# A normalised binary convolution: statistics of the first pair on VectorE from half loads, half-row signs, and new instruction orders on all engines

## The chip, the cores and the metric

One core of a Trainium2 chip runs the kernel. The metric is the device time of one execution in microseconds. The engines named are TensorE (PE), VectorE (DVE), ScalarE (ACT), GpSimd (POOL) and SyncE (SP), which issues the transfers.

## The reference

The input x has 64 images of 128 channels of 56 x 56. Cut to what is computed (the straight-through terms cancel in the forward pass):

```python
g = x.reshape(64, 32, 4, 56, 56)                     # groups of 4 channels
m, s = mean(g, axis=(2, 3, 4)), var(g, axis=(2, 3, 4))
v = ((g - m) / sqrt(s + 1e-5)).reshape(x.shape)
out = conv3x3(sign(v), mean(abs(w)) * sign(w))       # padding 1, 128 -> 128 channels
inv = gamma / sqrt(bn_var + 1e-5)
return x + (out * inv + (beta - bn_mean * inv) + v)
```

## The kernel before, in words

Images go in 32 pairs (n = 0 to 31, P = 32). One convolution computes both images of a pair: their signs are packed into one number, s1 * 3072 + s0, in a padded tile pk, and each of seven chunks of 8 rows (448 columns) takes nine matmuls. The sum of the second image is rounded out of the accumulator into bot (FP16) by ScalarE (`second`), and matmuls with a scaled negative identity (`take_out`) leave that of the first in PSUM. The chunks form two groups, 0 to 3 and 4 to 6; the last pair has four smaller ones.

Per pair the steps are these, with the line of the instruction:

- SyncE loads the two images (`load`, L174) into one of six buffers xt and stores them (`store_first`, `store_second`, L179 and L183). Its order is fixed: stores of two pairs, then loads of two pairs. A load waits for the store that frees its buffer, and what stands behind it waits too.
- ScalarE computes mean and sum of squares of the first image (`mean` L314, `squares` L319); VectorE does the second by seven bn_stats (`pieces` L462) and an aggregate (`channel_tuples` L468).
- GpSimd spreads the channel sums (`spread_out` L281), TensorE adds them over groups (`sum_group` L371), VectorE turns them into mean and variance (`group_mean` L477).
- ScalarE takes signs against the group mean (`sign` L326), one instruction for an image. VectorE packs them in two halves of 28 rows (`pack` L484).
- GpSimd makes scale and bias (`parameters` L256 to L263) and applies them to x in place (`scale` L273), two halves an image. The last of the four waits until the next pair's first pack is done.
- TensorE convolves (`sums` L384) and takes out (L393). VectorE adds the result to x (`finish_first` L492 from PSUM, `finish_second` L500 from bot).

Each engine executes its own list in order. All orders are written out by hand as loops over n. VectorE's order in iteration n is group_mean(n+1), pieces(n+2), channel_tuples(n+2), finish_first and finish_second of (n-1, 1), pack(n+1, 0), finish_first and finish_second of (n, 0), pack(n+1, 1). ScalarE's is second(n, 0), squares(n+2), mean(n+3), second(n, 1), the two signs of n+2. TensorE's is chunk 0, sum_group(n+1), chunk 1, take_out(n-1, 1), chunks 2 to 4, take_out(n, 0), chunks 5 and 6. GpSimd's is parameters(n), the four scales of n, spread_out(n+2). A chunk may start only when finish_first of the pair before has emptied its bank.

Before the pairs start, ScalarE takes signs and absolute sum of the weights, TensorE transposes the signs, and VectorE scales them into wT (`weights`, L441).

## Time and profile before

| | us |
|---|---|
| median of 3 runs | 517.06 |
| lowest and highest | 516.23, 517.08 |
| the profiled execution, as timed | 516.31 |
| its span, first to last instruction | 514.6 |

| engine | busy us | share | instructions |
|---|---|---|---|
| TensorE, matmuls | 480.8 | 93% | 2313 |
| VectorE | 479.9 | 93% | 537 |
| ScalarE | 462.6 | 90% | 262 |
| GpSimd | 357.9 | 70% | 338 |

The transfers moved 206.54 MB at a mean of 401 GB/s over the span. Busy shares are means over the whole span, so they do not say which resource a given stretch waits for. The rows further below are taken from single stretches; a row begins with its start in us from the first instruction, then its length.

### The profile page before, as it was taken

The page shows a single profiled execution, that of the slowest core. Times are in us where ns is not written, and L with a number is a line of the kernel's source. Part 1 is how long each engine was busy: PE and PEld are TensorE (multiplying, and loading weights), DVE is VectorE, ACT ScalarE, POOL GpSimd, SP SyncE. Part 2 cuts the span into 40 slices and gives each one's busy share as a digit, 9 for nine tenths or more (in the row PEclk, how much of TensorE's full clock was granted, in tenths as well). Part 3 has the DMA queues.
Part 4 walks back from the last instruction along what each step waited for, and adds up shares of the span by engine and source line. Part 5 has one row for each costly group of instructions (what it writes and reads, how often), then busy time and mean ns, then how long its engine had stood idle before and what let it go on. Part 6 is the DMA issues. An engine that isn't in the chain of part 4 may idle for free.

```text
span 514.6 us, 6639 instructions
## 1 busy us (share of the span) xinstructions
PE 480.8 (93%) x2313; PEld 405.6 (79%) x2313; DVE 479.9 (93%) x537; ACT 462.6 (90%) x262; POOL 357.9 (70%) x338
## 2 busy tenths in 40 slices
PE   0079999999999999999999999999999999999995
PEld 0078888888888888888888888888878888887884
DVE  1668999999999999999999999999999999999876
ACT  4899999999999999999999999999899898989721
POOL 1157767678767677887767778776767876666882
PEclk9999999999999999999999999999999999999999
DMA  8999895999999999999999999999999999996678
GB/s 293 427 427 397 321 426 225 391 404 430 428 428 427 432 428 422 429 426 430 426 430 426 428 426 432 427 431 425 426 420 432 428 427 428 430 427 283 251 325 332
DMA packets 20336, 206.54 MB, mean 401 GB/s; under 512 B 2768, under 2 KB 3024, under 8 KB 4432
## 3 DMA queue, kind: packets, MB, share of 16 engines
q1 hardware_dynamic: 19728, 206.12, 95.3%
q8 instruction: 19, 0.31, 0.2%
q10 hardware_dynamic: 576, 0.00, 0.1%
q14 instruction: 13, 0.11, 0.1%
HBM read 103.35 MB, written 102.76 MB: 401 GB/s over the span
## 4 chain that ended last, share of the span: by engine, by line
DVE 57%; DMA 24%; PE 10%; issue 6%; ACT 2%; DVEq 1%; SPq 1%; ACTq 0%
DVE tuples L462 16%; DVE xt L500 15%; DMA out_dram<-xt 15%; DVE pk L484 13%; DVE xt L492 11%; DMA xt<-in_x_dram 9%; PE conv L384 9%; DVE group L477 1%; ACT s L326 1%; PE conv L393 1%; ACT junk L314 1%; SPq L174 0%; DVEq L75 0%; SPq L179 0%; DVE chan L468 0%
## 5 line engine op out<-in xcount | busy, mean ns | idle before, releaser
L384 PE MATMUL conv<-pk,wT 128*128 128x448 f32 x2016 | 455.6, 380 | 11.0 <-DVE pk L484 9.1
L384 PEld LDWEIGHTS conv<-pk,wT 128*128 128x128 f32 x2016 | 378.0, 189 | 59.9 <-issue 13.0
L273 POOL TENSOR_SCALAR xt<-xt,xscale,xbias 128x1568 f32<-128x1568 f32 x128 | 213.5, 1682 | 112.4 <-DVE pk L484 109.1
L326 ACT ACTIVATE s<-xt,group 128x3136 fp8e4<-128x3136 f32 x64 | 182.8, 2904 | 5.8 <-DVE group L477 4.1
L462 DVE BATCH_NORM_STATS2 tuples<-xt 128x6 f32<-128x448 f32 x224 | 119.8, 605 | 7.6 <-DMA xt<-in_x_dram 7.6
L500 DVE SCALAR_TENSOR_TENSOR xt<-bot,oscale,xt 128x1792 f32<-128x1792 f16 (+1 forms) x66 | 123.0, 1863 | 0.7 <-POOL xt L273 0.5
L492 DVE SCALAR_TENSOR_TENSOR xt<-conv,oscale,xt 128x1792 f32<-128x1792 f32 (+1 forms) x66 | 116.7, 1768 | 6.3 <-PE conv L393 6.2
L336 ACT ACTIVATE bot<-conv 128x1792 f16<-128x1792 f32 (+1 forms) x66 | 94.3, 1428 | 24.4 <-PE conv L384 24.4
L484 DVE SCALAR_TENSOR_TENSOR pk<-s 128x1568 fp32r<-128x1568 fp8e4 x64 | 114.1, 1784 | 2.1 <-ACT s L326 2.1
L314 ACT ACTIVATE junk<-xt 128x3136 fp8e4<-128x3136 f32 x32 | 90.2, 2819 | 10.9 <-DMA xt<-in_x_dram 8.5
L319 ACT ACTIVATE junk<-xt,chan 128x3136 fp8e4<-128x3136 f32 x32 | 92.9, 2904 | 0.0
L258 POOL TENSOR_TENSOR rstd<-vare,halfneg 128x2 f32<-128x2 f32 x32 | 68.5, 2139 | 2.5
L393 PE MATMUL conv<-bot,negb 128*128 128x448 f16 x224 | 53.8, 355 | 0.2 <-ACT bot L336 0.2
L393 PEld LDWEIGHTS conv<-bot,negb 128*128 128x128 f16 x224 | 16.6, 98 | 24.8 <-ACT bot L336 8.2
L256 POOL TENSOR_TENSOR vare<-group,gneps 128x2 f32<-128x2 f32 x32 | 33.4, 1043 | 0.2 <-issue 0.2
L281 POOL TENSOR_TENSOR spread<-chan,place 128x24 f32<-128x24 f32 x32 | 7.5, 235 | 27.3 <-DVE chan L468 15.1
L260 POOL TENSOR_TENSOR mr<-group,rstd 128x2 f32<-128x2 f32 x32 | 22.0, 687 | 2.5
L371 PEld LDWEIGHTS small<-spread,same 128*128 128x128 f32 x64 | 12.6, 198 | 11.0 <-issue 9.6
L371 PE MATMUL small<-spread,same 128*128 128x24 f32 x64 | 10.0, 235 | 9.4 <-POOL spread L281 9.4
L477 DVE BATCH_NORM_AGGREGATE group<-small 128x2 f32<-128x12 f32 x64 | 9.3, 186 | 5.4 <-PE small L371 4.1
L468 DVE BATCH_NORM_AGGREGATE chan<-tuples 128x2 f32<-128x42 f32 x32 | 11.0, 345 | 1.1
L362 PE MATMUL conv<-ident,xt 128*128 128x128 bf16 x9 | 1.1, 309 | 8.2 <-ACT xt L303 8.2
(38 smaller groups left out, 38.3 us busy)
## 6 DMA issues: line engine op xcount, KB each, us to landing
xt<-in_x_dram SPq DMA_DIRECT2D x64, 1568.0 KB, 15.0
out_dram<-xt SPq DMA_DIRECT2D x60, 1568.0 KB, 15.0
out_dram<-xt SPq DMA_DIRECT2D x6, 448.0 KB, 2.6
out_dram<-xt SPq DMA_DIRECT2D x2, 896.0 KB, 4.3
out_dram<-xt SPq DMA_DIRECT2D x2, 672.0 KB, 3.2
xt<-in_L_conv_weight_dram SPq DMA_DIRECT2D x1, 576.0 KB, 4.7
out_dram<-xt SPq DMA_DIRECT2D x2, 224.0 KB, 2.5
bn<-in_L_conv_gamma_dram ACTq DMA_DIRECT2D x1, 0.5 KB, 4.9
```

Of the source, the lines that this page charges most:

```text
L258: pool.tensor_tensor(rstd[:, :], vare[:, :], halfneg[:, :], ALU.pow).then_inc(rstd_ready, 1)
L273: pool.tensor_scalar(part, part, xscale[:, h:h + 1], xbias[:, h:h + 1], ALU.mult, ALU.add)\
L314: act.activation(junk[:, :], xt[b][:, 0, :], ACT.Copy, saturate=False, scale=1.0 / HW, accum_out=chan[n % 2][:, 0, 1:2]).then_inc(act_mean, 1)
L319: act.activation(junk[:, :], xt[n % NB][:, 0, :], ACT.Square, saturate=False, scale=-1.0, bias=chan[n % 2][:, 0, 1:2], accum_out=chan[n % ...
L326: act.activation(s[:, h, :, :].rearrange("c h w -> c (h w)"), xt[n % NB][:, h, :], ACT.Sign, saturate=False, scale=-1.0, bias=group[n % 2] ...
L336: act.activation(bot[:, lo * CHUNK:hi * CHUNK].rearrange("o (q m) -> o q m", q=hi - lo), conv[:, lo:hi, 0:CHUNK], ACT.Copy, scale=TICK / ( ...
L384: last = pe.matmul(conv[:, c, 0:CHUNK], wT[:, t, :], pk[n % 2][:, c * ROWS + ky:(c + 1) * ROWS + ky, kx:kx + W], start=(t == 0), stop=(t = ...
L393: last = pe.matmul(conv[:, c, 0:CHUNK], negb[:, :], bot[:, c * CHUNK:(c + 1) * CHUNK], start=False, stop=True, skip_group_check=True)
L462: last = dve.bn_stats(tuples[n % 2][:, 2 * i:2 * i + 2, :].rearrange("c k j -> c (k j)"), xt[b][:, 1, i * PIECE:(i + 1) * PIECE])
L484: dve.scalar_tensor_tensor(out=pk[n % 2][:, 1 + lo:1 + hi, 1:1 + W], in0=s[:, 1, lo:hi, :], scalar=B, in1=s[:, 0, lo:hi, :], op0=ALU.mult, ...
L492: dve.scalar_tensor_tensor(out=part, in0=conv[:, lo:hi, 0:CHUNK], scalar=oscale[0][:, 0:1], in1=part, op0=ALU.mult, op1=ALU.add).then_inc( ...
L500: dve.scalar_tensor_tensor(out=part, in0=bot[:, lo:hi], scalar=oscale[1][:, 0:1], in1=part, op0=ALU.mult, op1=ALU.add).then_inc(bot_done, 1)
```

## The change

It does the following.

- Pair 0: each image is loaded by two transfers of half an image. VectorE measures both images (eight bn_stats of 392 elements each, `pieces_first`), with a spread, a group sum and a group mean for each image alone. ScalarE does no mean or squares for pair 0.
- Pair 0 is packed in pieces of 9, 16 and 31 rows; its second image's signs are taken in the same pieces, the first image's in one instruction.
- All other pairs: signs in halves of 28 rows, each pack waiting for its own rows only. Semaphores `signed` and `scaled` are split by image.
- The weight scaling into wT moves from VectorE to ScalarE.
- mean(n+3) and pieces(n+3) stand in iteration n behind second(n, 1) and the finishes of (n, 1). VectorE takes finish_second(n, 1) ahead of finish_first(n, 1), both ahead of the pieces.
- sum_group(n+2) stands at the end of TensorE's pair n. The first pairs have orders of their own on every engine.
- xscale and xbias have two buffers each. parameters(n+1) stands behind the scales of pair n, and for pair 31 ahead of those of pair 30.

The diff, cut to its core:

```diff
+    PKR0 = [(0, 9), (9, 25), (25, 56)]
+    HALF = HW // 2
+    PIECE0 = 392
...
+                if n == 0:
+                    for i in range(2):
+                        sp.dma_start(xt[0][:, h, i * HALF:(i + 1) * HALF], x_v[h, :, i * HALF:(i + 1) * HALF])\
+                            .then_inc(half_loaded[h][i], 16)
...
             pool.wait_ge(place_ready, 1)
-            spread_out(0)
+            spread_first(0)
+            spread_first(1)
             normalization()
+            parameters(0)
             spread_out(1)
-            for n in range(P):
-                parameters(n)
-                scale(n, 0)
-                scale(n, 1)
+            scale(0, 1, 0)
+            scale(0, 0, 0)
+            scale(0, 0, 1)
+            spread_out(2)
+            scale(0, 1, 1)
+            parameters(1)
+            scale(1, 0, 0)
+            scale(1, 0, 1)
+            scale(1, 1, 0)
+            spread_out(3)
+            scale(1, 1, 1)
+            parameters(2)
+            for n in range(2, P):
+                if n == P - 2:
+                    parameters(n + 1)
+                scale(n, 0, 0)
+                scale(n, 0, 1)
+                scale(n, 1, 0)
+                scale(n, 1, 1)
                 if there(n + 2):
                     spread_out(n + 2)
+                if n < P - 2:
+                    parameters(n + 1)
...
             act.wait_ge(const_ready, 1)
-            for n in range(-3, P):
-                if n == -3:
-                    weights()
-                if there(n):
-                    second(n, 0)
+            weights()
+            sign(0, 0, 0)
+            mean(1)
+            sign(0, 1, 0)
+            sign(0, 1, 1)
+            squares(1)
+            sign(0, 1, 2)
+            mean(2)
+            squares(2)
+            signs_of(1, 0)
+            second(0, 0)
+            second(0, 1)
+            sign(1, 0, 1)
+            mean(3)
+            sign(1, 1, 1)
+            squares(3)
+            signs_of(2, 0)
+            second(1, 0)
+            signs_of(2, 1)
+            second(1, 1)
+            mean(4)
+            signs_of(3, 0)
+            second(2, 0)
+            squares(4)
+            signs_of(3, 1)
+            second(2, 1)
+            mean(5)
+            signs_of(4, 0)
+            for n in range(3, P):
+                second(n, 0)
                 if there(n + 2):
                     squares(n + 2)
+                if there(n + 1):
+                    signs_of(n + 1, 1)
+                for g in range(1, len(groups(n))):
+                    second(n, g)
                 if there(n + 3):
                     mean(n + 3)
-                if there(n):
-                    for g in range(1, len(groups(n))):
-                        second(n, g)
                 if there(n + 2):
-                    sign(n + 2, 0)
-                    sign(n + 2, 1)
+                    signs_of(n + 2, 0)
...
+            sum_first(0)
+            sum_first(1)
+            pe.wait_ge(w_ready, (TAPS + TURNS - 1) // TURNS)
+            for n in range(P + 1):
                 if there(n):
                     sums(n, 0)
-                if there(n + 1):
-                    sum_group(n + 1)
-                if there(n):
-                    sums(n, 1)
+                    if n != 2:
+                        sums(n, 1)
...
                     sums(n, 3)
+                    if n == 0:
+                        sum_group(1)
                     sums(n, 4)
-                    take_out(n, 1 if n == P - 1 else 0)
+                    if n >= 2:
+                        take_out(n, 1 if n == P - 1 else 0)
                     sums(n, 5)
+                    if n == 1:
+                        take_out(n, 0)
+                        sum_group(3)
                     sums(n, 6)
+                    if n == 0:
+                        take_out(0, 0)
+                        take_out(0, 1)
+                        sum_group(2)
+                if n >= 2 and there(n + 2):
+                    sum_group(n + 2)
...
+            pieces_first(0)
+            group_mean_first(0)
+            pieces_first(1)
+            group_mean_first(1)
+            pack(0, 0)
+            pack(0, 1)
+            pieces(1)
+            pack(0, 2)
+            normalization()
+            channel_tuples(1)
+            group_mean(1)
+            pieces(2)
+            pack(1, 0)
+            channel_tuples(2)
+            finish_first(0, 0)
+            pieces(3)
+            group_mean(2)
+            pack(1, 1)
+            channel_tuples(3)
+            finish_first(0, 1)
+            finish_second(0, 0)
+            finish_second(0, 1)
+            pack(2, 0)
+            for n in range(1, P):
+                finish_first(n, 0)
+                finish_second(n, 0)
+                if n == P - 1:
...
+                else:
+                    pack(n + 1, 1)
+                    if there(n + 2):
+                        group_mean(n + 2)
+                    finish_second(n, 1)
+                    finish_first(n, 1)
+                if there(n + 3):
+                    pieces(n + 3)
+                    channel_tuples(n + 3)
                 if there(n + 2):
+                    pack(n + 2, 0)
```

## Rows read from the trace of the kernel before

**Rows 1.** The page: busy time and DMA share in 40 slices.
```profile
PE 480.8 (93%) x2313; PEld 405.6 (79%) x2313; DVE 479.9 (93%) x537; ACT 462.6 (90%) x262; POOL 357.9 (70%) x338
DMA  8999895999999999999999999999999999996678
```
**Rows 2.** Chain that ended last, in order: start, length, what.
```profile
62.44 3.66 DVE tuples L462 x7
...
345.00 3.70 DVE tuples L462 x7
...
466.68 3.80 DVE tuples L462 x7
```
**Rows 3.** Windows: length, busy time by engine, clock, DMA share, GB/s.
```profile
62.44:77.31 14.87, 14.87 (x74) 12.63 (x73) 14.76 (x17) 14.31 (x8) 10.60 (x8) 1.00 1.00 424
345.00:360.20 15.20, 15.20 (x75) 12.84 (x74) 15.09 (x18) 14.96 (x10) 11.14 (x9) 1.00 1.00 425
52.00:54.00 2.00, 1.87 (x9) 1.40 (x8) 2.00 (x2) 2.00 (x2) 1.07 (x1) 1.00 0.00 0
80.00:82.00 2.00, 2.00 (x11) 1.80 (x10) 1.97 (x4) 2.00 (x2) 2.00 (x2) 1.00 0.00 0
```
**Rows 4.** Waits of ScalarE (330:515) and VectorE (330:475): us, times, longest.
```profile
ACT junk L314 <- DMA xt<-in_x_dram: 5.7, 5, 1.3
DVE tuples L462 <- DMA xt<-in_x_dram: 2.5, 4, 0.7
```
**Rows 5.** Timeline of SyncE's issues: start, length, what.
```profile
53.20 0.35 SPq L179 DMA_DIRECT2D out_dram<-xt  x1
...
82.83 0.33 SPq L179 DMA_DIRECT2D out_dram<-xt  x1
```
**Rows 6.** Timeline of the start, 0:60.
```profile
6.86 1.16 ACT L303 ACTIVATE xt<-xt 128x1152 bf16<-128x1152 f32 x1
...
17.84 0.34 DVE L468 BATCH_NORM_AGGREGATE chan<-tuples 128x2 f32<-128x42 f32 x1
17.93 2.82 ACT L314 ACTIVATE junk<-xt 128x3136 fp8e4<-128x3136 f32 x1 [1.81 <-DMA xt<-in_x_dram]
...
19.36 0.29 DVE L477 BATCH_NORM_AGGREGATE group<-small 128x2 f32<-128x12 f32 x2 [1.18 <-PE small L371]
...
21.63 3.78 DVE L462 BATCH_NORM_STATS2 tuples<-xt 128x6 f32<-128x448 f32 x7 [1.98 <-DMA xt<-in_x_dram]
```
**Rows 7.** The page's groups by line: busy, mean ns, idle before.
```profile
L273 POOL TENSOR_SCALAR xt<-xt,xscale,xbias 128x1568 f32<-128x1568 f32 x128 | 213.5, 1682 | 112.4 <-DVE pk L484 109.1
L326 ACT ACTIVATE s<-xt,group 128x3136 fp8e4<-128x3136 f32 x64 | 182.8, 2904 | 5.8 <-DVE group L477 4.1
L462 DVE BATCH_NORM_STATS2 tuples<-xt 128x6 f32<-128x448 f32 x224 | 119.8, 605 | 7.6 <-DMA xt<-in_x_dram 7.6
...
L484 DVE SCALAR_TENSOR_TENSOR pk<-s 128x1568 fp32r<-128x1568 fp8e4 x64 | 114.1, 1784 | 2.1 <-ACT s L326 2.1
```
**Rows 8.** Timeline of TensorE in the first pairs.
```profile
28.41 3.70 PE L384 MATMUL conv<-pk,wT 128*128 128x448 f32 x9 [9.08 <-DVE pk L484]
...
32.19 8.01 PE L384 MATMUL conv<-pk,wT 128*128 128x448 f32 x36
...
55.89 4.31 PE L384 MATMUL conv<-pk,wT 128*128 128x448 f32 x19
```
**Rows 9.** finish_second of 1344 columns: two in the timeline, all by shape.
```profile
201.69 1.61 DVE L500 SCALAR_TENSOR_TENSOR xt<-bot,oscale,xt 128x1344 f32<-128x1344 f16 x1
...
500.05 2.72 DVE L500 SCALAR_TENSOR_TENSOR xt<-bot,oscale,xt 128x1344 f32<-128x1344 f16 x1
...
L500 DVE SCALAR_TENSOR_TENSOR xt<-bot,oscale,xt 128x1344 f32<-128x1344 f16 x31 | 54.5, 1758 | 0.0
```
**Rows 10.** Timeline 221.9:226.5: GpSimd's rstd and VectorE's pack.
```profile
222.28 2.35 POOL L258 TENSOR_TENSOR rstd<-vare,halfneg 128x2 f32<-128x2 f32 x1
224.01 1.78 DVE L484 SCALAR_TENSOR_TENSOR pk<-s 128x1568 fp32r<-128x1568 fp8e4 x1
```

More of the change, by code:

```diff
@@ L67, in there, with rows, packs, signs @@
         return 0 <= n < P
+    def rows(n):
+        return PKR0 if n == 0 else PKR
+    def packs(n, p):
+        return p + 1 if n == 0 else len(PKR0) + PKN * (n - 1) + p + 1
+    def signs(n, h, p):
+        first = 1 if h == 0 else len(PKR0)
+        return min(p + 1, first) if n == 0 else first + PKN * (n - 1) + p + 1
+    def landed(n):
+        return 16 * (n // NB if n % NB == 0 else n // NB + 1)
     def groups(n):
@@ L149, in gn_binary_conv_kernel @@
         affine_ready = sem("affine_ready")
-        signed = sem("signed")
-        scaled = sem("scaled")
+        signed = [sem(f"signed{h}") for h in range(2)]
+        scaled = [sem(f"scaled{h}") for h in range(2)]
         packed = sem("packed")
@@ L264, in parameters @@
                 pool.wait_ge(affine_ready, 2 * (n + 1))
-            def scale(n, h):
-                pool.wait_ge(signed, 2 * n + h + 1)
-                for q in range(JP):
-                    if h == 1 and q == JP - 1 and there(n + 1):
-                        pool.wait_ge(packed, PKN * (n + 1) + 1)
-                    part = xt[n % NB][:, h, q * JN:(q + 1) * JN]
-                    pool.tensor_scalar(part, part, xscale[:, h:h + 1], xbias[:, h:h + 1], ALU.mult, ALU.add)\
-                        .then_inc(scaled, 1)
@@ L276, in spread_out, with scale @@
-            def spread_out(n):
-                if n >= 1:
-                    pool.wait_ge(summed, n)
-                pool.wait_ge(act_square, n + 1)
-                pool.wait_ge(chan_ready, n + 1)
+            def scale(n, h, q):
+                pool.wait_ge(signed[h], signs(n, h, len(rows(n)) - 1))
+                if h == 1 and q == JP - 1 and there(n + 1):
+                    pool.wait_ge(packed, packs(n + 1, 0))
+                part = xt[n % NB][:, h, q * JN:(q + 1) * JN]
+                pool.tensor_scalar(part, part, xscale[n % 2][:, h:h + 1], xbias[n % 2][:, h:h + 1], ALU.mult, ALU.add)\
+                    .then_inc(scaled[h], 1)
@@ L376, in sums @@
                 g = group_of(n, c)
-                need = [hi >= min(H, ROWS * (c + 1) + 1) for lo, hi in PKR].index(True) + 1
-                pe.wait_ge(packed, PKN * n + need)
+                need = [hi >= min(H, ROWS * (c + 1) + 1) for lo, hi in rows(n)].index(True)
+                pe.wait_ge(packed, packs(n, need))
                 if n >= 1:
@@ L472, in group_mean @@
                 if n >= 2:
-                    dve.wait_ge(signed, 2 * (n - 1))
+                    for h in range(2):
+                        dve.wait_ge(signed[h], signs(n - 2, h, len(rows(n - 2)) - 1))
                     dve.wait_ge(affine_ready, 2 * (n - 1))
-                dve.wait_ge(summed, n + 1)
+                dve.wait_ge(summed, n)
                 for h in range(2):
@@ L479, in pack @@
             def pack(n, p):
-                dve.wait_ge(signed, 2 * (n + 1))
+                for h in range(2):
+                    dve.wait_ge(signed[h], signs(n, h, p))
                 if n >= 2:
                     dve.wait_ge(sums_done, G * (n - 1))
-                lo, hi = PKR[p]
+                lo, hi = rows(n)[p]
                 dve.scalar_tensor_tensor(out=pk[n % 2][:, 1 + lo:1 + hi, 1:1 + W], in0=s[:, 1, lo:hi, :], scalar=B,
@@ L488, in finish_first @@
                 lo, hi = groups(n)[g]
-                dve.wait_ge(scaled, 2 * JP * n + JP)
+                dve.wait_ge(scaled[0], JP * (n + 1))
                 dve.wait_ge(top_ready, G * n + g + 1)
@@ new lines, in _ @@
+            finish_second(0, 0)
[7 more added lines that the diff above has]
+                    finish_second(n, 1)
+                    for g in range(2, len(GRL)):
+                        finish_second(n, g)
+                        finish_first(n, g)
+                else:
+                    pack(n + 1, 1)
+                    if there(n + 2):
+                        group_mean(n + 2)
+                    finish_second(n, 1)
+                    finish_first(n, 1)
+                if there(n + 3):
+                    pieces(n + 3)
+                    channel_tuples(n + 3)
+                if there(n + 2):
+                    pack(n + 2, 0)
```

131 lines of the change are left out of this document (73 added, 58 removed).

## The prediction

> **What bounds the kernel now.** I read the page first, then TensorE's timeline from the first matmul, the chain of waits, the table by windows, SyncE's issues and the last 35 us of VectorE and GpSimd. The page says that three resources are near their limit together: TensorE and VectorE busy for 93%, and DMA at 9 tenths or more in nearly all slices [rows 1]. The chain goes by 14.87 us a pair for 19 pairs (62.44 to 345.00), then by 15.21 for 8 (345.00 to 466.68) [rows 2]. The windows name the two regimes: in the first TensorE has no idle time (14.87 of 14.87) while VectorE has 0.11 and ScalarE 0.56 us left; in the second DMA is full and the others wait [rows 3]. ScalarE waits there 5.7 us for loads and VectorE 2.5 us [rows 4]. So the time is: when convolution starts, plus 32 pairs at TensorE's rate, plus what DMA holds it back late (8 x 0.34 = 2.7 us), plus a tail. DMA starves early: nothing moves at 52:54 and at 80:82 [rows 3], because the first store is issued at 53.20 and those of pair 2 only at 82.83 [rows 5]. I write ff for finish_first, fs for finish_second, (n,g) for pair and group, c0 to c6 for the seven chunks.
>
> **The start.** ScalarE loses mean(0) and squares(0) (2.82 and about 2.9 us) and VectorE gains 16 bn_stats of 392 elements; from 605 ns for 448 [rows 7] they start about 0.47 us apart, 1.9 us for a half load. I take a whole image to land each 3.8 us (17.93 for pair 1's first, 21.63 for its second) [rows 6], so pair 0's second half images land near 12 and 14. Behind 14: four bn_stats, the aggregate, then as now 1.2 us from its end (18.18) to the group mean (19.36) [rows 6]: second mean known at 19.2. That gains nothing on 19.65. What decides is ScalarE's order: mean(1) stands ahead of the second image's signs, waits for the load at 17.93 and ends at 20.84. The half loads cost two more issues of 0.4 us on SyncE, hidden behind 1.9 us of transfer each (0 to 0.3 us if not). The three weight scalings moved to ScalarE (about 1.5 us) lie in its wait for the first mean: nothing. Sign time fits 1.16 us for 1152 elements and 2.90 for 3136 [rows 6, 7]: 0.14 us + 0.88 ns each. Nine rows (504) take 0.58; their packing, scaled down from 1.78 for 1568 [rows 7] with a fixed part, 0.7; 0.15 to TensorE. First matmul: 20.84 + 0.58 + 0.7 + 0.15 = 22.3 against 28.41, 6.1 us earlier.
>
> Not all of it stays. The first nine matmuls took 3.70 us and the next 36 took 8.01 [rows 8]: a cold stretch that costs 2.1 us over 63 matmuls at 0.211, and is paid again. The 31-row pack comes behind pieces(1), which waits for the load at 21.63: it ends at 29.1, before c3 wants it (30.0). Convolution 0 ends at 22.3 + 13.3 + 2.1 + 0.3 (sum_group) = 38.0. Only then comes take_out(0,0), and VectorE begins ff(0,0) at 38.9. From here VectorE's queue is the path: ff 2.0, pieces(3) 3.76, group mean 0.3, pack(1,1). For this pack GpSimd is in the way: its scale(1,0,1), second of two of 1.68 [rows 7] behind some 1.6 us of small work from 40.8 on, runs to about 45.7, so the pack waits 0.7 us. Then pack 1.7, aggregate 0.3, ff(0,1) 1.5, fs(0,0) 2.1, fs(0,1) 1.6, pack(2,0) 1.75, ff(1,0) 2.0. Sum from 38.9: 56.6, and TensorE may start convolution 2 at 56.75. Before, it began 18 matmuls after 55.89 [rows 8], at 59.7, with one sum_group (0.3) more still to do. **Gain 3.3 us**, bounds 1.5 (the pack collides twice more) and 4.5 (no collision, landings as now).
>
> **The steady loop.** TensorE has the same 63 + 7 matmuls and one sum_group a pair. VectorE has the same instructions; fs(n,1) and ff(n,1) stand ahead of pieces instead of behind, in reversed order. ScalarE has four half signs for two: 4 x 1.52 less overlap against 2 x 2.90, about 0.1 us more; bounds 0 and 0.4 (a whole fixed part twice is 0.28). It had 0.56 us left, of it 0.4 free. Laid beside TensorE, with c3 finished as zero: second(n,0) 0.1 to 1.7 (take_out wants it at 1.9), squares (as long as mean, with its read-out 3.1) to 4.7, signs to 7.6, pack(n+1,1) to 9.4, group mean 9.7, fs 11.2, ff 12.7 (wanted at 14.9), pieces and pack(n+2,0) to 18.4. sum_group now stands at the end of the pair, at 6.5; spread_out is ready at 5.6. Waits added to signs queue mean and second behind them, and the half signs are due before these waits end. I count no loss: period 14.87. GpSimd's three scales (4.97) now fit between fs(n,1) and pack(n+2,0), 5.5 us with 0.4 of small work ahead: margin 0.1. The bound upwards is a collision each pair, below.
>
> **DMA.** ff(n,1) now ends 1.8 us earlier against TensorE and both stores are issued then; pieces is wanted 3.8 us later, mean 4.3. Store 0 is issued at about 49, inside the first loads, and the stores of pair 2 at 78.5 instead of 82.83 [rows 5]: 56.6 + fs 2.0 + pack 1.7 + mean 0.3 + fs 1.6 + ff 1.5 is 63.7 for pair 1, and one period more. From there DMA is full, so the last load, waited for until 466.68 before [rows 2, 4], lands as much earlier, 4.4 us: 462.3. Needed, by the steady loop counted on from 56.75: 464.2. Margin 1.9 us, so the 2.7 us of late waiting go. **Gain 2.7**, bounds 0.2 (stores no earlier: 4.4 - 1.9 = 2.5 us of waiting come back) and 2.7.
>
> **The tail.** Here the order costs. Formerly parameters(31) stood between scale(30,1,1) and the scales of pair 31. Now they directly follow one another, and fs(30,0) is released by scale(30,1,1), so the next scale is already running when fs asks. The trace has this case: an fs of 1344 took 2.72 us beside scales, where others mostly take 1.61 and the mean with all collisions is 1.758 [rows 9]: 1.1 us each. Three instructions of VectorE (fs(30,0), pack(31,1), fs(30,1)) stand ahead of ff(30,1), which c4 of pair 31 waits for. With c3 of pair 30 finished as zero, fs(30,0) asks at 6.3 (pair 30's four scales, 6.65 us, start near -0.4, when pack(31,0) and parameters(31) are over), and 2.0 + 1.7 + 1.6 + 1.5 us on ff(30,1) is done at 13.1 undisturbed; c4 is due at 15.1. So 2.0 us are spare. Three full scales (1.66 each) minus 2.0 is 3.0 us; three of 1.1 is 1.3; none is 0. Between the ends I take **a loss of 2.0**, nearer the rows where a scale was met at random than to zero, since here the meeting is built in.
>
> Does GpSimd get in between two queued VectorE instructions? rstd, begun at 222.28 under fs, ended at 224.63, 0.55 us into the pack that was queued directly behind [rows 10]. So yes for a small one. The Trainium skill, SBUF — State Buffer, section "SBUF: two separate sides", says that a VectorE instruction with two SBUF inputs and a GpSimd one that reads SBUF hold a shared port pair in turn, each for its whole length, the other fully blocked. By that rule the two take turns and the tail loses the full 3.0; the row agrees that GpSimd is let in, but no row has a scale between two packs.
>
> **Sum.** -3.3 - 2.7 + 2.0 = -4.0 us. Span 514.6 to 510.6; the profiled execution's own 516.31 to 512.3; it lay 0.75 under the median, so the median 517.06 becomes **513.1**.
>
> **Rivals.**
> R1, full turns in the tail: loss 3.0 and not 2.0, **514.1**. For it: rstd's slip [rows 10]. Against: VectorE's queue could be served first.
> R2, no meeting in the tail: **511.1**. For it: nothing in the rows but that long scales were never seen to hold a pack (all 64 packs average 1.784).
> R3, DMA stays the late bound: SyncE's order (two pairs of stores ahead of two of loads) keeps the early hole and 2.5 us of waiting stay: **515.6**. For it: the hole at 80:82 [rows 3] came from that order. Against: every store is released earlier.
> R4, slower: from the steady loop. VectorE has 0.11 to 0.2 us left a pair. If a GpSimd scale meets pack(n+2,0) or fs(n,1) in each pair, as at 1.1 us a meeting in 500.05 [rows 9], even 0.45 us a pair puts VectorE at 15.16: 28 x 0.29 = 8.1 us, **521**. It decides from a collision of 0.3 us a pair (28 x 0.14), where the gain of 4.0 is eaten. The bound of the period is the same if half signs are dearer than I think: ScalarE passes 14.87 from 0.14 us too much on each. Against it: the times laid out above leave all a margin, if of 0.1 us.
> R5, the change does not do at the start what it says: the early matmuls only wait later, since VectorE's queue from 38.9 on has more collisions. Gain 0 there instead of 3.3: **516.4**.
>
> **How the numbers follow.** Forecast 0.38, R1 0.20, R2 0.15, R3 0.09, R4 0.12, R5 0.06. The forecast alone reaches from 511.8 to 514.3. The range takes in R1, R2, R3 and R5 with a margin of 1 us below R2 and leaves out R4 and what is beyond these: 510.0 to 517.0. A measurement of this kernel can tell a change from none above about 0.2%, 1.03 us. Faster by that: forecast, R1, R2, most of R3, a third of R5: 0.82. Within: 0.06. Slower: R4, 0.12.
>
> **What would show it.** First matmul at 22 to 22.5; ff(0,0) at 38.9; convolution 2 at 56.5 to 57.5. No slice of zero DMA at 52; stores of pair 2 at 78 to 79. Pieces 14.87 us apart to the end, with no wait on loads after 100. In the tail an fs(30,0) recorded at over 3 us and a TensorE gap of 1 to 3 us before c4 of pair 31. I am wrong if packs or fs of the steady loop are longer than 1.78 and 2.08, if ScalarE's busy share passes 98%, or if pieces wait for loads.

## The result, and the profile after

| | before | changed |
|---|---|---|
| median, us | 517.07 | 512.78 |
| lowest and highest | 516.23, 517.1 | 512.04, 513.11 |
| profiled execution, its span | 516.31, 514.6 | 512.04, 510.3 |

The ratio is 0.9918, with the 95% interval [0.9905, 0.993]: 4.3 us faster. The forecast was 513.1, 4.0 us faster.

The page of the changed kernel first: engine busy times, the DMA row, and four groups by line (busy, mean ns of one, idle before and its cause).

```profile
PE 481.4 (94%) x2315; PEld 406.6 (80%) x2315; DVE 481.8 (94%) x547; ACT 464.4 (91%) x325; POOL 398.0 (78%) x339
...
DMA  8999998999999999999999999999999999998459
...
L304 POOL TENSOR_SCALAR xt<-xt,xscale,xbias 128x1568 f32<-128x1568 f32 x128 | 217.9, 1716 | 68.9 <-DVE pk L608 63.1
L391 ACT ACTIVATE s<-xt,group 128x1568 fp8e4<-128x1568 f32 (+2 forms) x128 | 197.9, 1595 | 4.1 <-DVE group L578 3.3
L616 DVE SCALAR_TENSOR_TENSOR xt<-conv,oscale,xt 128x1792 f32<-128x1792 f32 (+1 forms) x66 | 118.3, 1794 | 5.4 <-POOL xt L304 3.5
L624 DVE SCALAR_TENSOR_TENSOR xt<-bot,oscale,xt 128x1792 f32<-128x1792 f16 (+1 forms) x66 | 119.7, 1814 | 2.7 <-POOL xt L304 2.1
```

Beside [rows 1], TensorE and VectorE have about the same busy time (0.6 and 1.9 us more) in 4.3 us less span. The DMA row has its low slices only near the end, and two new idle times name GpSimd's scale: 3.5 us ahead of a finish_first, 2.1 us ahead of finish_seconds. Nearly all of both lies in the tail (3.5 and 1.8 us after 470).

The start of the changed kernel, from its timeline (start, length, engine, line; in brackets the idle time before it and what ended it).

```profile
17.75 2.82 ACT L378 ACTIVATE junk<-xt 128x3136 fp8e4<-128x3136 f32 x1 [0.95 <-DMA xt<-in_x_dram]
...
18.95 0.21 DVE L578 BATCH_NORM_AGGREGATE group<-small 128x2 f32<-128x12 f32 x1 [0.98 <-PE small L465]
...
21.38 0.68 DVE L608 SCALAR_TENSOR_TENSOR pk<-s 128x504 fp32r<-128x504 fp8e4 x1 [2.21 <-ACT s L391]
...
22.21 9.32 PE L485 MATMUL conv<-pk,wT 128*128 128x448 f32 x36 [3.29 <-DVE pk L608]
...
38.33 2.08 DVE L616 SCALAR_TENSOR_TENSOR xt<-conv,oscale,xt 128x1792 f32<-128x1792 f32 x1 [0.62 <-PE conv L494]
...
44.65 1.81 DVE L608 SCALAR_TENSOR_TENSOR pk<-s 128x1568 fp32r<-128x1568 fp8e4 x1 [0.35 <-ACT s L391]
...
48.20 0.35 SPq L211 DMA_DIRECT2D out_dram<-xt  x1
...
55.59 2.13 PE L485 MATMUL conv<-pk,wT 128*128 128x448 f32 x9 [0.21 <-DVE xt L616]
...
77.33 0.33 SPq L211 DMA_DIRECT2D out_dram<-xt  x1
```

The second group mean is known at 18.95, but the first pack begins at 21.38: between them ScalarE finishes mean(1), which began at 17.75. Convolution 2 begins at 55.59. The stores of pair 2 are issued at 77.33, not at 82.83 [rows 5].

Windows of the changed kernel: length, busy time of TensorE, its weight loads, VectorE, ScalarE and GpSimd, the granted clock, DMA share and GB/s.

```profile
196.28:211.16 14.88, 14.88 (x74) 12.64 (x73) 14.74 (x17) 14.49 (x11) 12.46 (x11) 1.00 1.01 429
345.00:359.88 14.88, 14.88 (x74) 12.65 (x73) 14.75 (x17) 14.49 (x11) 12.40 (x11) 1.00 1.00 426
52.00:56.00 4.00, 3.79 (x20) 2.75 (x19) 4.00 (x3) 3.55 (x3) 2.34 (x3) 1.00 1.01 430
76.00:80.00 4.00, 4.00 (x21) 3.58 (x20) 4.00 (x7) 3.30 (x3) 3.90 (x4) 1.00 0.48 201
494.00:496.00 2.00, 1.98 (x10) 1.44 (x8) 2.00 (x2) 0.00 (x0) 2.00 (x2) 1.00 0.03 8
496.00:498.00 2.00, 0.84 (x4) 0.80 (x5) 2.00 (x2) 0.92 (x1) 2.00 (x2) 1.00 0.10 40
506.00:508.00 2.00, 0.00 (x0) 0.00 (x0) 0.34 (x1) 0.00 (x0) 0.00 (x0) 0.71 1.02 403
```

Early and late pair are alike: 14.88 us, TensorE without a gap. Beside the 15.20 of [rows 3] nothing waits for loads any more; between 100 and 470 us the waits list has no load at all. The hole at 52 is gone, and one at 76 to 80 stays. At the end DMA is all but idle from 494 to 498 (0.03 and 0.10) and still full at 506 to 508, when VectorE has 0.34 us of work left and the others none. The kernel before has a thin stretch too (a DMA share of 0.18 at 498 to 500), but its transfers are over some 2.1 us behind VectorE's last instruction; here it takes 3.0 us.

The tail of the changed kernel, GpSimd, VectorE, TensorE and SyncE's issues (one scale of the eight also by itself).

```profile
480.83 17.82 POOL L304 TENSOR_SCALAR xt<-xt,xscale,xbias 128x1568 f32<-128x1568 f32 x8
...
483.29 7.92 PE L485 MATMUL conv<-pk,wT 128*128 128x448 f32 x36
484.16 2.08 DVE L616 SCALAR_TENSOR_TENSOR xt<-conv,oscale,xt 128x1792 f32<-128x1792 f32 x1 [3.49 <-POOL xt L304]
487.45 3.48 DVE L624 SCALAR_TENSOR_TENSOR xt<-bot,oscale,xt 128x1792 f32<-128x1792 f16 x1 [1.20 <-POOL xt L304]
...
489.03 5.05 POOL L304 TENSOR_SCALAR xt<-xt,xscale,xbias 128x1568 f32<-128x1568 f32 x1
...
490.85 1.78 DVE L608 SCALAR_TENSOR_TENSOR pk<-s 128x1568 fp32r<-128x1568 fp8e4 x1
492.55 2.94 DVE L624 SCALAR_TENSOR_TENSOR xt<-bot,oscale,xt 128x1344 f32<-128x1344 f16 x1
495.41 2.66 DVE L616 SCALAR_TENSOR_TENSOR xt<-conv,oscale,xt 128x1344 f32<-128x1344 f32 x2
...
497.04 0.33 SPq L220 DMA_DIRECT2D out_dram<-xt  x1
497.16 2.14 PE L485 MATMUL conv<-pk,wT 128*128 128x448 f32 x9 [1.18 <-DVE xt L616]
...
505.67 0.68 DVE L616 SCALAR_TENSOR_TENSOR xt<-conv,oscale,xt 128x448 f32<-128x448 f32 x1
```

And of the kernel before, from its timeline: TensorE's run of 36 matmuls whose second half opens convolution 31, and VectorE's last instruction.

```profile
489.90 7.93 PE L384 MATMUL conv<-pk,wT 128*128 128x448 f32 x36
...
510.83 0.68 DVE L492 SCALAR_TENSOR_TENSOR xt<-conv,oscale,xt 128x448 f32<-128x448 f32 x1
```

**Where the time went.** Convolution 31 starts 18 matmuls (3.8 us) into such a run: at 493.7 before, and at 487.1 in the changed kernel, where the run begins at 483.29. That is 6.6 us gained. VectorE ends at 511.51 before and 506.35 after: 5.2 are left. From there to the end of the span, 3.1 us of last stores became 3.95: 4.3 are left. The tail lost 1.4 + 0.9 = 2.3.

### The profile page after: what moved, and what is told of

Read it like the earlier page. It is cut to its first block, busy times and chain, and to the rows that moved or that the text cites. A ratio compares the mean times of both kernels' runs of the same rounds, so it can differ in the third digit from the quotient of the medians.

```text
span 510.3 us, 6846 instructions
## 1 busy us (share of the span) xinstructions
PE 481.4 (94%) x2315; PEld 406.6 (80%) x2315; DVE 481.8 (94%) x547; ACT 464.4 (91%) x325; POOL 398.0 (78%) x339
## 4 chain that ended last, share of the span: by engine, by line
PE 86%; DVE 3%; issue 1%; ACT 0%; DVEq 0%
PE conv L485 77%; PE conv L494 8%; DVE xt L616 1%; DVE xt L624 1%; PE small L472 1%; DVE pk L608 1%; ACT bot L405 0%; DVEq L95 0%; DVEq L622 0%; DVEq L614 0%
## 5 line engine op out<-in xcount | busy, mean ns | idle before, releaser
L304 POOL TENSOR_SCALAR xt<-xt,xscale,xbias 128x1568 f32<-128x1568 f32 x128 | 217.9, 1716 | 68.9 <-DVE pk L608 63.1
L391 ACT ACTIVATE s<-xt,group 128x1568 fp8e4<-128x1568 f32 (+2 forms) x128 | 197.9, 1595 | 4.1 <-DVE group L578 3.3
L624 DVE SCALAR_TENSOR_TENSOR xt<-bot,oscale,xt 128x1792 f32<-128x1792 f16 (+1 forms) x66 | 119.7, 1814 | 2.7 <-POOL xt L304 2.1
L608 DVE SCALAR_TENSOR_TENSOR pk<-s 128x1568 fp32r<-128x1568 fp8e4 (+2 forms) x65 | 113.1, 1740 | 4.2 <-ACT s L391 2.8
L584 DVE BATCH_NORM_STATS2 tuples<-xt 128x6 f32<-128x448 f32 x217 | 117.0, 610 | 0.0
L383 ACT ACTIVATE junk<-xt,chan 128x3136 fp8e4<-128x3136 f32 x31 | 90.0, 2902 | 0.0
L378 ACT ACTIVATE junk<-xt 128x3136 fp8e4<-128x3136 f32 x31 | 87.1, 2811 | 0.9 <-DMA xt<-in_x_dram 0.9
L288 POOL TENSOR_TENSOR vare<-group,gneps 128x2 f32<-128x2 f32 x32 | 58.1, 1817 | 0.2
L292 POOL TENSOR_TENSOR mr<-group,rstd 128x2 f32<-128x2 f32 x32 | 32.8, 1024 | 2.5
L320 POOL TENSOR_TENSOR spread<-chan,place 128x24 f32<-128x24 f32 x31 | 7.1, 230 | 10.4 <-DVE chan L590 10.4
L569 DVE BATCH_NORM_STATS2 tuples_first<-xt 128x6 f32<-128x392 f32 x16 | 7.7, 550 | 6.3 <-DMA xt<-in_x_dram 6.3
## 6 DMA issues: line engine op xcount, KB each, us to landing
xt<-in_x_dram SPq DMA_DIRECT2D x62, 1568.0 KB, 15.1
```

The costliest lines, as they stand in the source:

```text
L304: pool.tensor_scalar(part, part, xscale[n % 2][:, h:h + 1], xbias[n % 2][:, h:h + 1], ALU.mult, ALU.add)\
L378: act.activation(junk[:, :], xt[b][:, 0, :], ACT.Copy, saturate=False, scale=1.0 / HW, accum_out=chan[n % 2][:, 0, 1:2]).then_inc(act_mean, 1)
L383: act.activation(junk[:, :], xt[n % NB][:, 0, :], ACT.Square, saturate=False, scale=-1.0, bias=chan[n % 2][:, 0, 1:2], accum_out=chan[n % ...
L391: act.activation(s[:, h, lo:hi, :].rearrange("c h w -> c (h w)"), xt[n % NB][:, h, lo * W:hi * W], ACT.Sign, saturate=False, scale=-1.0, b ...
L584: last = dve.bn_stats(tuples[n % 2][:, 2 * i:2 * i + 2, :].rearrange("c k j -> c (k j)"), xt[b][:, 1, i * PIECE:(i + 1) * PIECE])
L608: dve.scalar_tensor_tensor(out=pk[n % 2][:, 1 + lo:1 + hi, 1:1 + W], in0=s[:, 1, lo:hi, :], scalar=B, in1=s[:, 0, lo:hi, :], op0=ALU.mult, ...
```

## The experiments

Each run stands beside the kernel before on the same chip. Variants that shared a chip are compared by their medians (those of the tail with the repeat, those with a store more or less only with their own before); others by their ratios, times 517.

### The changed kernel once more

> The changed kernel as it is, for comparison on one chip with the three that follow. Both theories expect 512.8 us (512.0 to 513.1 so far) against 517.1 for the kernel before, a TensorE gap of 1.2 us in front of c4 of pair 31, and an fs(30,1) of 2.94 us.

512.12 us (511.87 to 512.78), ratio 0.9919 [0.9904, 0.9934]. The result repeats, and the runs below are read against it.

### The tail: parameters(31) behind the scales of pair 30

```diff
-                if n == P - 2:
-                    parameters(n + 1)
                 scale(n, 0, 0)
...
-                if n < P - 2:
+                if there(n + 1):
                     parameters(n + 1)
```

> parameters(31) goes back between the scales of pair 30 and those of pair 31. Theory (the scales of pair 31 hold VectorE up in the tail because nothing stands between them and those of pair 30): GpSimd's small instructions are the ones that get blocked under fs and pack, the scales of pair 31 begin only when fs(30,1) is through, the gap of 1.2 us before c4 goes, and with parameters(31) out of the way ff(30,0) comes earlier too: 1.2 to 2.3 us faster than the changed kernel, 510.5 to 511.6. Rival (the tail is set by take_out, ScalarE and the last stores, the gap before c4 is only filled with other waiting): within 0.4 us of the changed kernel.

509.91 us (509.79 to 510.07), ratio 0.9873 [0.9857, 0.989]: 2.2 us better. Its timeline, GpSimd's scales and VectorE:

```profile
477.81 8.12 POOL L304 TENSOR_SCALAR xt<-xt,xscale,xbias 128x1568 f32<-128x1568 f32 x4
...
483.85 2.08 DVE L614 SCALAR_TENSOR_TENSOR xt<-conv,oscale,xt 128x1792 f32<-128x1792 f32 x1 [2.75 <-PE conv L492]
...
485.96 2.08 DVE L622 SCALAR_TENSOR_TENSOR xt<-bot,oscale,xt 128x1792 f32<-128x1792 f16 x1
...
489.67 1.61 DVE L622 SCALAR_TENSOR_TENSOR xt<-bot,oscale,xt 128x1344 f32<-128x1344 f16 x1
```

The scales of pair 30 start 3.0 us earlier than the 480.83 above. finish_first(30,0) now waits for TensorE and not for a scale, finish_second(30,0) follows it without a wait, and neither finish_second meets a scale (2.08, 1.61). The gap ahead of c4 is gone. VectorE ends at 505.03, and 3.2 us later, at 508.2, the span: both parts of the loss went. VectorE still waits 1.28 and 2.14 us for scales of pair 31 further on, and its end does not suffer by it. Two things changed at once here, the meeting and the late start of the scales; the next two kernels take away the meeting and leave the late start.

### The tail: the scales of pair 31 kept back until finish_second(30,1)

```diff
+                if n == P - 1:
+                    pool.wait_ge(bot_done, G * n)
                 scale(n, 0, 0)
```

> The first scale of pair 31 waits until fs(30,1) is done; parameters(31) stays ahead of the scales of pair 30. Theory (meeting of scales with fs(30,0), pack(31,1), fs(30,1)): fs(30,0) records 2.08 and fs(30,1) 1.6 us, the gap before c4 goes, 1.2 to 2.0 us faster than the changed kernel, if the four scales (6.6 us from then) do not come too late for fs(31,0). Rival (arbitration is not the cause): the same 2.9 us fs, no gain. Second rival (gating makes the scales late): fs(31,0) waits for GpSimd by 1 us or more and the gain is given back.

511.8 us (511.44 to 512.39), ratio 0.9912 [0.9897, 0.9926]: no difference that can be told from the changed kernel. Its VectorE in the timeline:

```profile
487.69 2.09 DVE L626 SCALAR_TENSOR_TENSOR xt<-bot,oscale,xt 128x1792 f32<-128x1792 f16 x1 [1.23 <-POOL xt L304]
...
496.46 1.15 DVE L618 SCALAR_TENSOR_TENSOR xt<-conv,oscale,xt 128x896 f32<-128x896 f32 x1 [1.92 <-POOL xt L304]
...
499.76 1.15 DVE L626 SCALAR_TENSOR_TENSOR xt<-bot,oscale,xt 128x896 f32<-128x896 f16 x1 [2.15 <-POOL xt L304]
```

The meeting is gone (2.09 for 3.48), and it comes back as two new waits for the scales of pair 31, now late themselves: 1.92 and 2.15 us. VectorE's last instruction ends at 506.34, as in the changed kernel (506.35). Holding these scales back does not buy the meeting off; it moves the delay.

### The tail: scales of pair 31 on 8 columns

```diff
-                part = xt[n % NB][:, h, q * JN:(q + 1) * JN]
+                part = xt[n % NB][:, h, q * JN:(q + 1) * JN] if n < P - 1 else xt[n % NB][:, h, q * JN:q * JN + 8]
```

> The four scales of pair 31 cover only 8 columns each (the rest of pair 31 isn't scaled, which leaves out that part of the result), so GpSimd takes nearly nothing of the port in the tail and can be late for nobody. Theory: the upper limit of what the meeting costs, 1.2 to 2.3 us faster than the changed kernel; if it lies with the two reorderings, they take all there is. Rival (the tail's other terms): no more than 0.4 us.

511.2 us (510.95 to 511.94), ratio 0.9901 [0.9887, 0.9916]: 0.9 us better than the repeat by the medians, and the intervals of the two ratios overlap. From its timeline:

```profile
484.32 7.92 PE L485 MATMUL conv<-pk,wT 128*128 128x448 f32 x36
485.21 2.08 DVE L616 SCALAR_TENSOR_TENSOR xt<-conv,oscale,xt 128x1792 f32<-128x1792 f32 x1 [3.50 <-POOL xt L304]
...
505.25 0.68 DVE L616 SCALAR_TENSOR_TENSOR xt<-conv,oscale,xt 128x448 f32<-128x448 f32 x1
```

finish_first(30,0) still waits 3.5 us for a scale of pair 30, as in the changed kernel (3.49): the late start of these scales is all there. Yet there is no gap ahead of c4. The five traces side by side, in us:

| | convolution 31 begins | VectorE ends | between | from there to the end of the span |
|---|---|---|---|---|
| before | 493.70 | 511.51 | 17.81 | 3.1 |
| changed | 487.09 | 506.35 | 19.26 | 3.95 |
| parameters(31) behind the scales | 487.22 | 505.03 | 17.81 | 3.2 |
| scales of pair 31 kept back | 487.29 | 506.34 | 19.05 | 3.4 |
| scales of pair 31 on 8 columns | 488.12 | 505.93 | 17.81 | 4.3 |

So the late start alone costs nothing by VectorE's end: without the scales of pair 31 the whole 1.4 us is back. The other way round, a meeting with the scales of pair 30 on time, was not run. With these on time, as where parameters(31) stands behind them, VectorE has about 2.8 us to spare before c4 (an estimate from the trace of that run: 0.75 us of waiting for TensorE ahead of finish_first(30,1) and 2.0 us behind it), and the meeting took 2.7. It is the sum of the two delays that is too long.

The time shows less of this than the trace. The profiled execution is the slowest of its four, and its convolution 31 begins 1.0 us later than in the changed kernel because its first 36 matmuls took 10.40 us and not 9.32. And 4.3 us pass from VectorE's last instruction to the end. DMA is at 0.86 to 1.0 until 508 there, and then runs on to 509.5 at a share of 0.05 to 0.09, so a few packets come late; why is not shown, nor whether it is so in the other three executions. How the 2.2 us that moving parameters(31) gains divide between the two delays can't be read from the times.

### The start: the first signs ahead of mean(1)

```diff
             sign(0, 0, 0)
-            mean(1)
             sign(0, 1, 0)
             sign(0, 1, 1)
-            squares(1)
             sign(0, 1, 2)
+            mean(1)
+            squares(1)
```

> All three sign pieces of pair 0's second image stand ahead of mean(1) on ScalarE, so the first matmul no longer waits behind mean(1) and its load at 17.75. Theory (after the first matmul the start is bound by the queues of VectorE and ScalarE, so a still earlier first matmul brings nothing): first matmul near 20.7 instead of 22.2, but squares(2), the signs of pair 1 and second(0,0) come 1.5 to 2 us later, ff(0,0) at 39 to 40 instead of 38.3; time 0.5 to 1.7 us slower than the changed kernel. Rival (the time follows the first matmul): 1.5 us faster.

517.66 us (513.49 to 517.93, eleven runs, nine of them from 517.48 up), ratio 1.0002 [0.9986, 1.0018]: 4.3 us worse than the changed kernel by the ratios (0.0083), 5 by the medians, where half a microsecond to less than two was expected. TensorE in its timeline, then its windows (TensorE's busy time, the granted clock, DMA share, GB/s):

```profile
38.90 2.79 PE L494 MATMUL conv<-bot,negb 128*128 128x448 f16 x7 [2.72 <-ACT bot L405]
...
42.92 13.95 PE L485 MATMUL conv<-pk,wT 128*128 128x448 f32 x54 [0.98 <-DVE xt L616]
...
38.00:40.00 2.00, 1.10 (x4) 0.51 1.00 420
...
46.00:48.00 2.00, 2.00 (x7) 0.50 1.01 416
```

The first matmul does come earlier, at 20.88. But take_out(0,0) then waits 2.72 us for ScalarE's second(0,0), which stands behind mean and squares. After that idle time the granted clock is 0.5, the lower of TensorE's two levels (1.2 of 2.4 GHz), for some ten microseconds; the same 54 matmuls take 13.95 us where the changed kernel takes 11.92. The theory of the order alone does not give this. The executions themselves point at the clock: in the fastest (513.49) its mean over the run is 0.997, in the nine from 517.48 up 0.987 to 0.992. Whether it is the cause is the next run's question.

### The same with the gap filled

```diff
                     if n == 0:
+                        pe.wait_ge(group_ready, 4)
+                        for _ in range(44):
+                            pe.matmul(small[:, 64:64 + C], ident[:, :], ident[:, :], start=True, stop=True)
                         take_out(0, 0)
```

> The kernel with the signs first, as in b1, with 44 matmuls of 128 columns into an unused part of the small bank in the place where TensorE stood idle for 2.7 us before take_out(0,0) (their results are not used). In b1 the granted clock fell to 0.5 behind that idle time and stayed there to about 48. Theory (b1's 5 us come from the clock that fell after the idle time, and only about 1 us from the order itself): the clock stays at 1.0, the 54 matmuls after it take 11.9 instead of 13.95 us, and the time is 513.0 to 514.0, as in b1's fastest run (513.49). Rival (ScalarE's late second(0,0) and what follows cost all of the 5 us): same as b1, 517 to 518.

513.67 us (513.51 to 515.13), ratio 0.9939 [0.9925, 0.9953]. TensorE in its timeline:

```profile
36.46 2.63 PE L531 MATMUL small<-ident 128*128 128x128 bf16 x44
...
42.33 11.85 PE L485 MATMUL conv<-pk,wT 128*128 128x448 f32 x54 [1.23 <-DVE xt L619]
```

Forty-four matmuls whose result nobody reads fill the gap; the granted clock stays at 1.00 through 38 to 50, and the 54 matmuls take 11.85 us. So about 3.3 us by the ratios (1.0002 - 0.9939 = 0.0063), some 4 by the medians, came with the lower clock, and 1 (0.9939 against 0.9919) is the order itself. The 54 matmuls make up 2.1 of them. The rest is what the delay led to: with the signs first and no filling, pack(1,1) lasts 3.06 us (2.13 with the gap filled), and at 76.05 TensorE waits 1.17 us for GpSimd's spread_out, where it waits 0.4 at most in the changed kernel and with the gap filled. So mean(1), which the prediction named as what delays the first matmul, stands well ahead of the signs: what it delays there it saves before take_out(0,0). The Trainium skill, TensorE: Matmul & The Clock Gate, section "What's actually happening", says that the array has two clock states and that recent activity decides which; these two runs agree (granted clock 0.50 and 13.95 us, 1.00 and 11.85 us, for the same work).

### The start: whole loads for pair 0

```diff
-                    for i in range(2):
-                        sp.dma_start(xt[0][:, h, i * HALF:(i + 1) * HALF], x_v[h, :, i * HALF:(i + 1) * HALF])\
-                            .then_inc(half_loaded[h][i], 16)
+                    sp.dma_start(xt[0][:, h, :], x_v[h]).then_inc(half_loaded[h][0], 16)
```

> Pair 0 comes in two transfers of a whole image instead of four of half an image; all else as in the changed kernel. By the trace: bn_stats of image 0 begin at 10.1 instead of 8.2, so its mean is known 1.9 us later (15.7), the pieces of image 1 begin later by the same and its mean is known at 21.1 instead of 19.15, which is 0.5 us behind mean(1)'s end at 20.57. Theory: first matmul 0.5 us later, 22.7, and at most 0.5 us slower in all. Rival (the half loads are what the gain of the start rests on): 1.5 to 2 us slower.

513.19 us (512.67 to 514.07), ratio 0.993 [0.9917, 0.9943]: 0.6 us worse, though the intervals overlap. In its trace the second group mean comes at 20.88 instead of 18.95, the first matmul at 23.08 (22.21), convolution 2 at 56.27 (55.59). Of 1.9 us earlier statistics 0.7 arrive at convolution 2: mean(1) stands between.

### Best version: the moved parameters, and TensorE busy ahead of the first chunk

To the edit on parameters(31) this adds matmuls on the identity into a free bank, 30 after sum_first(0) and 28 after sum_first(1).

```diff
             sum_first(0)
+            warm(30)
             sum_first(1)
+            warm(28)
```

> The kernel of a2 with 58 unused matmuls of 128 columns on TensorE while it waits for the first pack (13.7 to about 21.7). Before, the first 36 matmuls took 9.2 to 10.4 us against 7.6 at full rate, different from run to run. Theory: they now take 7.6 to 8.0 us, but ff(0,0) waits for second(0,0) on ScalarE at 38.2 anyway where the slow stretch was short, so the median gains only 0.2 to 0.6 us (509.3 to 509.8) and the spread between runs shrinks. Rival 1 (the start follows the first convolution): 1.6 us or more faster. Rival 2 (the filling matmuls come too late out of the way of the first chunk): slower.

509.61 us (509.47 to 510.1), ratio 0.9856 [0.9843, 0.987]: 7.5 us faster than before, the best here. One row of TensorE in its timeline:

```profile
22.14 5.92 PE L483 MATMUL conv<-pk,wT 128*128 128x448 f32 x27 [0.28 <-DVE pk L612]
```

27 matmuls take 5.92 us, 0.219 each, where the changed kernel takes 9.32 for 36, 0.259 each. Most of it doesn't last, since the third piece of the pack is late instead: finish_first(0,0) begins 0.2 us earlier (38.15 for 38.33), convolution 2 at 55.35 for 55.59. Against the version with only the moved parameters (0.9873) the gain of 0.0017 is within the intervals; what the extra matmuls bring in time is not shown.

### The loop: whole signs again from pair 5

```diff
-                lo, hi = (0, H) if n == 0 and h == 0 else rows(n)[p]
+                whole = n >= 5
+                if whole and p == 1:
+                    return
+                lo, hi = (0, H) if (n == 0 and h == 0) or whole else rows(n)[p]
...
+                if n >= 4 and there(n + 3):
+                    mean(n + 3)
                 if there(n + 1):
                     signs_of(n + 1, 1)
```

(The count by which a whole sign raises its semaphore, and the old place of mean for these pairs, are left out.)

> From pair 5 on signs are taken an image at a time, as before the change, and mean(n+3) stands before second(n,1) again, 4.2 us earlier; VectorE's order stays. Theory (the half signs themselves bring nothing, but they make room for the later mean, and this keeps the loads from being late): TensorE's period stays 14.87 while loads are on time, then ScalarE waits for loads late in the run as in the kernel before, 0.5 to 2.7 us slower than the changed kernel. Rival 1 (a later mean was not needed, the DMA's margin came from earlier stores): same time within 0.4 us. Rival 2 (whole signs hold up the packs each pair): the period grows, 3 us slower or more.

518.76 us (518.17 to 520.36), ratio 1.0042 [1.0028, 1.0057]: 6.4 us worse than the changed kernel, and slower than the kernel before. From its waits (us, times, longest; 100 to 470) and its windows, as above:

```profile
ACT s L394 <- DVE group L605: 15.9, 24, 0.8
...
95.00:100.00 5.00, 2.98 (x12) 0.86 1.03 439
100.00:105.00 5.00, 5.00 (x22) 0.80 0.97 346
```

ScalarE waits in nearly every pair for the group mean, and two pairs take 29.99 us where they took 29.76. Over 26 pairs that is 3.0 us. The rest lies at the change of order: at 98.46 TensorE has waited 2.02 us for bot, and the granted clock there is 0.86 and 0.80. The theory that took the half signs for no more than a small cost in the loop fell. But more than half of the 6.4 us lies at the one change of order, which is of this run's own making; the 3.0 us that the loop loses would by themselves leave the kernel faster than the one before. The run also moves mean(n+3), so it does not say how much of the 3.0 us comes from the signs.

### DMA: one store more, two stores less

One kernel stores the first image of pair 8 twice, the second time to rows that pair 31 overwrites later, and the load that reuses the buffer waits for it. Two kernels, of before and of the change, store only the first 448 columns of pairs 8 and 9:

```diff
+                k = CHUNK if n in (8, 9) else HW
-                sp.dma_start(out_v[2 * n], xt[n % NB][:, 0, :]).then_inc(stored[n % NB][0], 16)
+                sp.dma_start(out_v[2 * n, :, 0:k], xt[n % NB][:, 0, 0:k]).then_inc(stored[n % NB][0], 16)
```

> One more store of a whole image (1.6 MB, 3.8 us of transfer) beside store_first(8), into a place of the output that pair 31 writes over later. My step says that the loads have 1.9 us to spare at pair 31. Theory: 3.8 minus the spare comes out, 1 to 2.5 us slower than the changed kernel, with ScalarE waiting for the last loads. Rival 1 (no spare, DMA is the bound of the changed kernel as well): 3.8 us slower. Rival 2 (spare of more than 3.8 us): no change.

514.08 us (513.43 to 514.68), ratio 0.9944 [0.9932, 0.9955]: 1.3 us worse. From its waits between 100 and 470, where the changed kernel has no load:

```profile
ACT junk L383 <- DMA xt<-in_x_dram: 2.7, 3, 1.1
```

A transfer of one image takes 3.8 us here, and 1.3 of them show: DMA had some 2.5 us to spare, where the prediction counted 1.9.

> The kernel before, where the four stores of pairs 8 and 9 write only one chunk of seven (the rest of these images isn't written): 5.5 MB or 13 us of transfer less, long before the late stretch. Theory (2.7 us of the late stretch, where the chain goes by 15.21 us a pair, are DMA's): period 14.87 to the end, no waits for loads after 330, 2.5 to 2.9 us faster than the kernel before, 514.3. Rival (the longer period comes from elsewhere): same time within 0.5 us.

The kernel before with the shortened stores: 514.01 us (513.8 to 514.75), ratio 0.9951 [0.9937, 0.9965], 2.7 us faster than before. Its window in the stretch where [rows 3] has 15.20:

```profile
345.00:359.87 14.87, 14.87 (x73) 12.59 (x73) 14.83 (x17) 14.34 (x9) 10.88 (x10) 1.00 1.01 426
```

> The same four short stores in the changed kernel. Theory (its loads are on time throughout): same time as the changed kernel within 0.4 us, 512.8. Rival (DMA holds it too, somewhere that the waits don't show): 1 us faster or more.

The changed kernel with the same shortened stores: 512.54 us (511.94 to 513.09), ratio 0.9921 [0.9908, 0.9933], no change. Data taken away is worth 2.7 us before and nothing after: the late bound by DMA was there, cost 2.7 us, and the change removed it.

## Why the prediction came out as it did

| step | forecast | measured |
|---|---|---|
| start | -3.3 | -4.4 |
| late DMA | -2.7 | -2.7 |
| steady loop | 0 | +0.5 (0.3 for the period, 0.2 for sum_group) |
| tail | +2.0 | +2.3 |
| sum | -4.0 | -4.3 |

The sum is nearer to the forecast than its terms: the start gained 1.1 us more than forecast, and the loop (0.5) and the tail (0.3) lost more, which all but cancels. That part of the agreement is luck.

**The start was right in mechanism and mis-sized by 1.1 us.** The first matmul came at 22.21 (forecast 22.3), for the reason given: mean(1). The cold stretch was paid again: 36 matmuls in 9.32 us, where 36 at 0.211 are 7.6. finish_first(0,0) came at 38.33 (38.9) and convolution 2 at 55.59 (56.75). Of the 1.16 us, 0.6 lie ahead of finish_first(0,0); the other 0.6 are the meeting of pack(1,1) with a scale that I priced at 0.7. GpSimd's small work was over at 41.3, not at 42.4, so scale(1,0,1) ended before the pack asked. By the prediction's way of counting (59.7 + 0.3 - 55.59) the gain is 4.4. Rival R5, no gain at the start, is refuted. No run puts mean and squares of pair 0 back on ScalarE, so how much of the earlier first matmul comes from moving these statistics is argued from the rows and not shown; the half loads are worth 0.6 us at most.

**The DMA step was right.** Its size is what the shortened stores took from the kernel before and not from the changed one. Stores of pair 2 came at 77.33 (forecast 78.5), and the margin was 2.5 us, not 1.9. R3, that SyncE's order keeps DMA the bound, had its early hole right (0.48 of a full share at 76 to 80) and its consequence wrong.

**The steady loop was right, with one part underrated.** The period is 14.88. From convolution 2 to convolution 31 the change gains 6.6 - 4.1 = 2.5: 2.7 from DMA, less 29 x 0.01 for the period, plus 0.13 for the sum_group that no longer lies between them. (I had priced a sum_group at 0.3; in the chain it takes 0.13. That is the 0.2 of the table.) Half signs take 1.595 us each, where I took 1.52. Four are then 0.6 us more than two whole ones by length (6.38 against 5.8), yet ScalarE's busy time grew only from 14.31 to 14.49 a pair [rows 3], and it set nothing. R4, the slower side, did not come: packs average 1.764 us, finish_second of 1344 columns 1.609 instead of 1.758 [rows 9]. But the run with whole signs shows how near it lay: 0.12 us a pair makes 3.0 us.

**The tail was right in mechanism; that its size fits is in part luck.** The rows I had asked for came: finish_second(30,0) at 3.48 us and a gap of 1.18 ahead of c4. Of the three meetings I laid out two took place, at 1.40 and 1.33 us over 2.08 and 1.61; pack(31,1) was not held up (1.78). Added to the 13.1 at which finish_first(30,1) would end alone, and 0.2 for a later request, they pass the 15.1 at which c4 is due by 0.9, and the gap is 1.2. That is nearly all of the 1.4 us lost before VectorE's end, and the run with 8 columns gives all of it back. So the term that I priced at 2.0 measured 1.4.

Two things the step left out. First, I priced the tail by TensorE and VectorE only. Stores of finish_first(30,1) were issued at 497.04, and behind them some 11 us of transfers at 400 GB/s had still to run; the last 0.9 us of the loss are DMA, all but idle from 494 to 498 because the finishes were late. No term stood for them, and they bring the 1.4 to 2.3. Second, I took the start of pair 30's scales as given (near -0.4) and did not ask what moving parameters(31) ahead of them does: 3.0 us of delay. It is in my layout, where it has eaten the spare time down to 2.0 us, but I counted only the meeting as the cost of the new order. Undoing the move takes both delays away and gives 2.2 of the 2.3 us back; keeping the meeting away alone gives 0.3 (the scales then being late themselves) and 0.9.

R1, full turns, is refuted for the pack, R2, no meeting, by the rows above; their times (514.1 and 511.1) lay within 1.7 us of the result, so the total alone would not have told the three apart.

## What to carry to other kernels

Where an instruction list is moved past another on a queue, list every instruction that now starts later as well as the ones that now meet: a late start of 3.0 us and a meeting of 2.7 us met the same spare time before c4. The first fits into it alone, the sum does not, and putting five small instructions of GpSimd back behind four scales took both away, for 2.2 us. A transfer bound is tested by taking data away from both kernels; the one that gains had it. And the end of a kernel has its own balance of transfers: the last stores must be issued while DMA still has time to move them beside the computing.

## What the runs showed of the hardware beyond what I expected

**A gap of 2.7 us on TensorE cost more than itself.** After it the granted clock stood at 0.5 for some 10 us, and 3.3 to 4 us were lost on top of the order, 2.1 of them in the matmuls that ran at this clock. The gap of 1.2 us ahead of c4 in the changed kernel did not do this (1.00 at 496 to 498).

**The granted clock does not tell everything of the first matmuls.** It is 1.00 from 22.2 on, yet the first 36 matmuls took 9.15 to 10.4 us in the traces of the kernels with this start, where full speed is 7.6. The longest was in the run with the shortened scales. The row can't be leaned on there: it also shows 1.00 at 0 to 5 and 20 to 22 us, where TensorE has nothing to do.

**GpSimd and VectorE take turns, but not in strict order.** The scale issued at 489.03, when finish_second(30,0) was running, lasted 5.05 us for 1.66 of work: it was held up by that instruction and by pack(31,1) behind it, since it ends at 494.08, 1.5 us behind the pack, and came in only ahead of finish_second(30,1), which lasted 2.94 for 1.61. The Trainium skill, SBUF — State Buffer, section "SBUF: two separate sides", says that the one that starts first holds the port pair for its whole length. The long finish_seconds agree with that. It does not settle the pack, which was begun at 490.85, after the scale had been waiting for 1.8 us, and still went first. Who is served when both wait can't be read from the page or from these rows.
